# One DMA transpose per group of four rows for the late queries of a causal attention, on eight cores

**Trace summary.** The page is one execution under the profiler, slowest core; times in us unless marked ns, Lnnn a source line. Parts: engine busy times, 40 slices in busy tenths (PEclk is TensorE's granted clock), DMA queues, the critical chain, the costliest instruction groups (busy, mean ns, idle before and its releaser), DMA issues.

```text
span 2837.7 us, 33715 instructions; the slowest of 8 cores (2793.1 to 2837.7 us)
## 1 busy us (share of the span) xinstructions
PE 2491.6 (88%) x11354; PEld 1133.3 (40%) x11584; DVE 1147.1 (40%) x1976; ACT 635.9 (22%) x1239; POOL 322.4 (11%) x491
## 2 busy tenths in 40 slices
PE   5855597879959999999997399999999999999978
PEld 2323343334424444444443144444444444444433
DVE  2465545868747882121232233333211212103334
ACT  2455512545535551000000200012110000000000
POOL 3355500000000000100000000000000000000000
PEclk9977798999989999999999699999999999999989
DMA  9999994899999996744598996659644444336676
GB/s 160 261 183 173 172 239 127 148 142 176 150 114 164 169 166 118 112 81 75 121 231 164 224 180 134 144 113 196 148 75 77 80 75 75 67 54 132 126 159 197
DMA packets 462728, 404.49 MB, mean 143 GB/s; under 512 B 330976, under 2 KB 371936, under 8 KB 460384
## 3 DMA queue, kind: packets, MB, share of 16 engines
q0 software_dynamic: 58992, 168.38, 37.6%
q1 hardware_dynamic: 403568, 233.93, 37.1%
HBM read 413.32 MB, written 77.59 MB: 173 GB/s over the span
## 4 chain that ended last, share of the span: by engine, by line
PE 66%; DMA 16%; SPq 8%; DVE 4%; issue 4%; ACT 1%; POOL 1%; DVEq 0%; ACTq 0%; POOLq 0%
PE SD L948 11%; PE SC L948 9%; PE SA L948 7%; PE SB L948 7%; PE SD L990 5%; PE SC L990 5%; PE SA L990 5%; PE SB L990 4%; SPq L480 4%; DMA rl<-z_d 4%; DMA PTo<-P 3%; SPq L469 2%; PE SC L871 2%; DMA dw<-wd 2%; PE SA L845 2%
## 5 line engine op out<-in xcount | busy, mean ns | idle before, releaser
L948 PE MATMUL SD<-yT,uw 128*128 128x512 bf16 x1502 | 353.1, 382 | 1.6
L948 PE MATMUL SC<-yT,gw 128*128 128x512 bf16 x1250 | 290.8, 381 | 1.4
L948 PE MATMUL SA<-yT,gw 128*128 128x512 bf16 x1003 | 228.3, 383 | 8.2 <-DVE gw L1281 7.1
L948 PE MATMUL SB<-yT,uw 128*128 128x512 bf16 x1005 | 225.1, 379 | 1.0
L948 PEld LDWEIGHTS SD<-yT,uw 128*128 128x128 bf16 x1536 | 150.6, 98 | 180.1 <-issue 4.3
L1221 DVE TENSOR_REDUCE nmx<-SA 128x1 f32<-128x1024 f32 (+7 forms) x171 | 188.5, 1102 | 82.5 <-PE SA L845 51.7
L1292 DVE TENSOR_SCALAR dw<-dw 128x2048 bf16<-128x2048 bf16 x83 | 56.6, 690 | 363.9 <-DMA dw<-wd 363.9
L990 PE MATMUL SA<-dw,H 128*128 128x512 bf16 x603 | 144.9, 391 | 58.1 <-DVE dw L1292 57.5
L1087 ACT ACTIVATE P<-SA,nmx 128x1024 bf16<-128x1024 f32 x128 | 142.6, 1114 | 227.5 <-DVE nmx L1221 182.7
L948 PEld LDWEIGHTS SC<-yT,gw 128*128 128x128 bf16 x1280 | 125.5, 98 | 151.2 <-issue 4.3
L1308 DVE SCALAR_TENSOR_TENSOR H<-SD,suT,gs 128x512 bf16<-128x512 f32 x66 | 49.3, 750 | 322.7 <-PE SD L948 322.7
(11 more groups left out here) (252 smaller groups left out, 3104.6 us busy)
## 6 DMA issues: line engine op xcount, KB each, us to landing
gw<-wg POOLq DMA_DIRECT2D x88, 512.0 KB, 5.5
uw<-wu POOLq DMA_DIRECT2D x88, 512.0 KB, 5.6
dw<-wd POOLq DMA_DIRECT2D x83, 512.0 KB, 7.9
z_d<-zy SPq DMA_DIRECT2D x72, 256.0 KB, 5.7
rl<-z_d SPq DMA_DIRECT2D x72, 256.0 KB, 6.4
zy<-y_d SPq DMA_DIRECT2D x64, 256.0 KB, 10.8
y<-rl SPq DMA_DIRECT2D x48, 256.0 KB, 5.3
wob<-wo POOLq DMA_DIRECT2D x16, 512.0 KB, 7.5
```

Source lines behind the costliest of these rows:

```text
L948: m = t.matmul(bank, wt[:, kc * 128:(kc + 1) * 128], yT[:, kc, b * 512:b * 512 + 512], start=kc == 0, stop=kc == 15)
```

**Starting point.**

| | before |
|---|---|
| time, median of 3 runs | 2838.18 us (2827.79 to 3027.73) |
| the profiled execution: its own time, span of its slowest core | 2839.2 us, 2837.7 us |
| TensorE busy over the span | 2491.6 us (88%) |
| VectorE, ScalarE, GpSimd busy | 1147.1, 635.9, 322.4 us |
| chain that ended last: PE, DMA, SyncE's queue | 66%, 16%, 8% |
| exponentials of the late stage: first start, last start | 482.0 us, 1064.6 us |

**Task.**

```python
# one layer; x: [8, 2048, 2048] f32, 16 heads of 128, FFN width 5632
c_kv, x_dq = x @ W_dkv, x @ W_dq                   # latent width 128
q = concat(x_dq W_qc, rope(x_dq W_qr));  k = concat(c_kv W_uk, rope(x W_kr))
v = c_kv W_uv
attn = softmax(where(causal, q k^T, -inf) / sqrt(128))
x = layernorm(x + (attn v) @ W_o)
gate = silu(x @ ((wq_gate - 128) * s_gate)^T);  up = x @ ((wq_up - 128) * s_up)^T
x = layernorm(x + (gate * up) @ ((wq_down - 128) * s_down)^T)
```

**Modification.** For the late queries a group's four rows now lie side by side in one buffer (42 blocks of 128 keys for rows 8 to 11, 58 for rows 12 to 15), and one DMA transpose per group replaces four. The transposed blocks land row after row instead of interleaved in lines of 512 queries. One semaphore per group replaces one per row, and ScalarE waits for it at a group's first row. The products with V take two rows of 256 columns where they took up to 512 columns, as the early stage does already.

```diff
-        PT1 = [at("PTe1", TE1, [128, 12, 512], BF16),
-               at("PTo1", TO1, [128, 16, 512], BF16)]
+        PT1 = [at("PTe1", TE1, [128, 42, 128], BF16),
+               at("PTo1", TO1, [128, 58, 128], BF16)]
+        PG1 = [at("PGe1", PE1, [128, 42 * 128], BF16),
+               at("PGo1", PO1, [128, 58 * 128], BF16)]
...
-        dT1 = [sem("dT1_%d" % i) for i in range(8, 16)]
+        dT1 = [sem("dT1_%d" % i) for i in range(2)]
...
-            def row_transposes(g):
+            def late_transpose(g):
                 h, j = group_at(g)
-                for i in range(4 * j, 4 * j + 4):
-                    q.wait_ge(gN, 4 * g + i % 4 + 1)
-                    if i % 4 == 0:
-                        if g >= NG0 + 2:
-                            q.wait_ge(pO, g - 1)
-                    q.dma_start_transpose(
-                        probs_t(g)[:, 0:i + 1, (i % 4) * 128:(i % 4) * 128 + 128],
-                        probs(h, i)[:, :]).then_inc(dT1[i - 8], 16)
+                q.wait_ge(gN, 4 * g + 4)
+                if g >= NG0 + 2:
+                    q.wait_ge(pO, g - 1)
+                q.dma_start_transpose(PT1[j - 2][:, :, :], PG1[j - 2][:, :]
+                                      ).then_inc(dT1[j - 2], 16)
...
-                if late:
-                    m = t.matmul(value_bank(g)[:, r0 * 128:512], V1[h % 2][:, kb, :],
-                                 probs_t(g)[:, kb, r0 * 128:512],
-                                 start=kb == 0, stop=kb == 4 * j + 3)
-                else:
...
+                for r, n in ((0, 2), (1, 1), (2, 2), (3, 1)):
+                    if r < r0 or (r % 2 == 1 and r > r0):
+                        continue
+                    step = 4 * j + r + 1
+                    at0 = 4 * j * r + r * (r + 1) // 2 + kb
+                    m = t.matmul(
+                        value_bank(g)[:, r * 128:(r + n) * 128],
+                        V1[h % 2][:, kb, :] if late else V0[:, h, kb, :],
+                        probs_t(g)[:, at0:at0 + step * (n - 1) + 1:step, :],
+                        start=kb == 0 and r == 0, stop=kb == 4 * j + 3)
...
-                if c == 0 and st >= NS0 and h >= 1:
-                    s.wait_ge(dT1[i - 8], 16 * h)
+                if c == 0 and st >= NS0 and h >= 1 and i % 4 == 0:
+                    s.wait_ge(dT1[i // 4 - 2], 16 * h)
```

More of the change, by code:

```diff
@@ L287, in build_program @@
         for i in range(8, 16):
-            off = PE1 if i < 12 else PO1
-            off += 256 * sum(r + 1 for r in range(i // 4 * 4, i))
-            P1[i] = at("P1_%d" % i, off, [128, (i + 1) * 128], BF16)
+            off = 128 * sum(r + 1 for r in range(i // 4 * 4, i))
+            P1[i] = PG1[i // 4 - 2][:, off:off + (i + 1) * 128]
         def probs(h, i):
@@ L295, in probs_t @@
         def probs_t(g):
-            return PT1[group_at(g)[1] - 2]
+            h, j = group_at(g)
+            return PT[j, h % 2] if g < NG0 else PT1[j - 2]
         wob = [at("wob%d" % k, HR + 4096 * k, [128, E], BF16) for k in range(16)]
@@ L418, in wait_row_transposed @@
             else:
-                for r in range(4):
-                    eng.wait_ge(dT1[4 * (j - 2) + r], 16 * uses)
+                eng.wait_ge(dT1[j - 2], 16 * uses)
         def sync_program(q):
@@ L535, in sync_program @@
             for h in range(NH):
-                row_transposes(NG0 + 2 * h)
+                late_transpose(NG0 + 2 * h)
                 if h + 2 < NH:
@@ L542, in sync_program @@
                     v_load(h + 1)
-                row_transposes(NG0 + 2 * h + 1)
+                late_transpose(NG0 + 2 * h + 1)
             def z_load(k, e, t):
```

**After the run.** The edit cost 7.2% of the run time.

| | before | after |
|---|---|---|
| time, median | 2932.95 us of 4 runs (fastest 2827.79) | 3040.65 us of 4 runs (fastest 3029.26) |
| ratio | | 1.072, interval 1.0645 to 1.0794 |
| the profiled execution, span of its slowest core | 2839.2, 2837.7 us | 3029.26, 3027.7 us |
| TensorE busy | 2491.6 us (88%) | 2549.0 us (84%) |

The change makes the kernel slower by 7.2%, some 200 us.

The account below looks back on a forecast made before the run. TensorE's own work set the late stage's beat; group transposes would now stall ScalarE, then TensorE: 337 us, less 45 already waited and some 60, plus 10 to 20 for the clock, about +250 us, 3090 us (2960 to 3210).

Parts of the forecast that it names:

- The cause: Late stage, single probability buffers: reuse waits for the whole group's transpose, which starts at LAST+6; next exponential LAST+9, slack about 6 us.
- The path: Late stage: ScalarE, and two steps later TensorE, wait about 9 and 13.5 us per head, 15 times: 337 us.
- the sum: Whole kernel: 337 us of waits, less 45 and some 60 us, plus 10 to 20 us for the clock: about +250 us.
- the transfer: Late group transposes: 0.30 us per block and 2.4 us of tail, so 42 blocks take 15 us and 58 take 19.5.
- The lead: Late stage: slack of three steps, about 6 us, between the group transpose's earliest start and the next exponential into its buffer.
- The 60 us: Late stage: some 60 us off the waits, as a stalled stage asks for weights less often and blocks fall towards 0.17 us.
- The clock: Granted clock, 0.90 in the middle stretch before the change: may add 10 to 20 us.
- Products of 256 columns: Late stage's products with V: splitting the 512-column products, with equal columns, costs 0 to 20 us, an estimate.
- The other side: Late transposes: row landing under 0.1 us per block relieves DMA engines, stalls vanish, kernel about 2790 us; no separate chance given.

**Why the prediction was right, and which terms were off.**

It forecast 3090 us (2960 to 3210) and a slower kernel; the kernel took 3040.65 us, 1.072 of before.

*The cause.* The prediction said that the probability buffers, single in the late stage (the attention of the last 1024 queries), are released too late: the transpose of a whole group can start only after its fourth row is divided, three steps of about 2 us before the next head's first exponential into the same buffer. That is the cause that the runs show. With the late start and the wait for the whole group put into the old kernel alone, and nothing else of the change, it took 3039.32 us, 1.073 of before; with four transposes per group and a wait per row put back into the changed kernel, and its landing and products kept, 0.9985 (0.9948 to 1.0022). Neither half does it alone: with the late start the kernel took 1.021 of before, with the wait for the group 1.026. The full loss comes only where the whole transfer lies between a buffer's last row and its first reuse.

*The path.* The prediction had ScalarE wait and TensorE after it, since a score step waits for the exponential two steps back. In the trace after, ScalarE waits 263 us for transposes (45 before) and TensorE 238 us for exponentials (61 before), and the late stage takes 776 us where it took 586; the stretch behind it takes 1771 us in both. But the sum let all of ScalarE's waiting pass into the kernel's time, and it does not. ScalarE's waiting grew by 218 us, TensorE's idle time in the stage by 143: from 586 - 499.5 = 86.5 us to 776 - 546.1 = 229.9. TensorE's waits for exponentials grew by 177 us only, and its own waits for transposes, 32 us before, fell to 6, as the products now find their operand long landed. The other 47 of the 190 us are TensorE's busy time, most of it the clock's (below).

*The sizes.* The mis-sized term of the waits is the transfer: 15 us for 42 blocks and 19.5 for 58, taken from early transposes of 26 blocks. It was 11.0 and 14.2 us (medians). The lead was a little under the 6 us forecast, 4.9 and 3.8 us in the head looked at. So ScalarE waited 6.6 and 10.9 us per head in place of 9 and 13.5. The 60 us that the prediction took off, because a stalled stage asks for weights less often, was meant for this, and by the waits (337 - 263 = 74 us) about right.

*The clock.* Put at 10 to 20 us. The granted clock in the late stage fell from 0.93 to 0.83, and TensorE's busy time rose by 47 us. Some 10 us of this are not real (an estimate: the trace before lacks 48 of the stage's 2367 products, at a mean of 0.215 us). The split products do not explain the rest: with four transposes and four waits back and the split products kept, TensorE was busy for 503.8 us at 0.93 (54 records missing); with the late start and the whole wait put into the old kernel, whose products are not split, for 545.1 us at 0.82. Behind a stop six products of the FFN ran at the lower of the clock's two levels, 2.56 us where they took 1.29 in an unbroken stretch. First the trace after, then the one before (start us, us, what):

```profile
877.39 13.83 DMA PTo<-PGo
...
893.72 2.56 PE SD L940 x6
```

```profile
653.44 1.29 PE SD L948 x6
```

So the clock took some 35 us of TensorE's time, more than the forecast. What the stage would take with the same stops at the higher clock was not tried.

*What was luck.* The forecast was +250 us, the growth some +200. After the 60 us its waits were 277 us, near the 263 measured. What it counted too much, by letting every wait through to TensorE, and what it counted too little, for the clock, went opposite ways, and that they partly cancelled was luck.

*Products of 256 columns.* Splitting the products with V was put at 0 to 20 us; the run that kept the split products and the new landing, with four transposes and four waits per group back, lies between -0.5% and +0.2% of before, about -15 to +6 us. The 384 more products (11,968 in place of 11,584, by their weight loads) are not to be seen in the time.

*The other side.* The strongest case against the forecast was that landing row by row makes a block much cheaper and frees the DMA engines. Four transposes per group that land row by row took 4.1 and 7.8 us to land where interleaved ones took 4.0 and 7.4, and the DMA share of the stage was 0.95 and 0.94. The Trainium skill, DMA: Bandwidth & Descriptors, Latency and other measured facts, gives DMA transposes 261 GB/s with a non-contiguous middle dimension and about 350 to 400 GB/s where it is contiguous. Here only the landing was made contiguous, the rows are read alike in both kernels, and no such gain shows.

*How the wait looks in a trace.* It is one gap per group, 30 in all, on an engine that is idle most of the time anyway (ScalarE is busy 301 of 776 us). The Trainium skill, Perfetto Trace Analysis, Optimization Strategy, says that the same gap repeating on the engine that should be saturated can mean too few buffers for the next tile. The trace agrees: 36 stops of TensorE's score products in the stage, 238 us, end with an exponential, and the exponentials' long waits end with a transpose that still read their buffer. A second buffer was not tried.

**What to carry to other kernels.**

Before merging transfers, write down for each buffer when its first part is wanted again and when its last part is ready: a merged transfer is released by the last and blocks the first, so its whole length must fit between the two. Where it does not fit, a start and a wait per part keep the work flowing (a second buffer may do so too, but was not tried); a queue that looks overloaded (0.94 of the DMA engines' time) cost ScalarE 45 us and TensorE's products 32 us of waiting when each part was released on its own, against 263 us of ScalarE's waiting at a share of 0.64. Price the merged transfer by one of its own length in its own stage, not by a shorter one elsewhere, and look for the price of a stop in TensorE's busy time too, not in its idle time alone.

**What the runs showed of the hardware.**

- A transposed block has no fixed price. In the changed kernel's trace the queue was held 7.39 us (median) by 26 blocks in the early stage, but 6.70 by 42 and 8.84 by 58 in the late one. The DMA engines' share was 0.99 from 152 to 376 us and 0.64 in the late stage; that this is the reason was not tried by itself.
- The DMA share is not traffic. The late stage moved about 90 MB before and after; the DMA engines were shown busy for 0.94 x 586 = 551 us before and 0.64 x 776 = 497 us after.
- Starting the same row transposes later in the old kernel, with their waits unchanged, moved waiting from ScalarE (45 to 30 us) to TensorE's products (32 to 76 us), and the kernel grew by 2.1% (1.1% to 3.1%).
- Six products of 512 columns took 2.56 us behind a stop of TensorE and 1.29 us in an unbroken stretch; over the late stage the granted clock fell from 0.93 to 0.83 as TensorE's idle time grew by 143 us.
